# Opening of attention: low parts by VectorE, scores of the first sequence as a small transfer of their own, result seeds in eight transfers

### What does this kernel compute?

```python
def _gate(x, Wsel):
    s = jax.nn.sigmoid(jnp.einsum('bsd,hed->bhse', x, Wsel))
    _, idx = jax.lax.top_k(s, K)
    mask = jax.nn.one_hot(idx, E, dtype=s.dtype).sum(-2)
    return s * mask

def _moe_attn(x, Wq, Wk, Wv, Wo, Wsel_v, Wsel_o):
    q = _rope(jnp.einsum('bsd,hdp->bhsp', x, Wq))
    k = _rope(jnp.einsum('bsd,hdp->bhsp', x, Wk))
    gv = _gate(x, Wsel_v)
    v = jnp.einsum('bsd,bhse,hedp->bhsp', x, gv, Wv)
    att = jax.nn.softmax(jnp.einsum('bhsp,bhtp->bhst', q, k) / np.sqrt(P), axis=-1)
    o = jnp.einsum('bhst,bhtp->bhsp', att, v)
    go = _gate(x, Wsel_o)
    return jnp.einsum('bhsp,bhse,hepd->bsd', o, go, Wo)
...
src = src + _moe_attn(src, Wq, Wk, Wv, Wo, Wsel_v, Wsel_o)
```

### What does the change do?

VectorE computes the low parts of the first sequence and of the first `wqk` and `wv`, and GpSimd no longer does. The gate scores of the first sequence come in a transfer of their own, ahead of the tables and `wv`, and the other seven sequences' scores come later. VectorE's four searches for a maximum stand between its other opening work, not behind it. The transfer of `spread` moves from the first place to one behind `wv`, its conversion on ScalarE behind the high parts of `wv`, and the load of the activation table ahead of the first high part. GpSimd's one transfer of 4096 KB into `acc` becomes eight of 512 KB, issued by SyncE in the iterations of the first pair, each behind the load of the next sequence. TensorE and VectorE wait for `consts_done` in each iteration where they waited once.

```diff
--- before.py
+++ after.py
@@ -972,6 +972,7 @@
...
         tables_loaded, scores_loaded, acc_loaded = sem("tables_loaded"), sem("scores_loaded"), sem("acc_loaded")
+        rank_loaded = sem("rank_loaded")
         top_done, rank_step, gates_done, held = sem("top_done"), sem("rank_step"), sem("gates_done"), sem("held")
@@ -1006,7 +1007,7 @@
...
         def _(sp):
-            for s in (v_psum, s_psum, out_psum, acc_done, vsum_done, og_done, xT_low, gate_step, top_done, rank_step):
+            for s in (v_psum, s_psum, acc_loaded, out_psum, acc_done, vsum_done, og_done, xT_low, gate_step, top_done, rank_step):
                 sp.sem_inc(s, CREDIT)
@@ -1017,7 +1018,7 @@
...
-            def pair(j, more):
+            def pair(j, more, seeds=False):
                 if more:
@@ -1026,26 +1027,37 @@
...
                     load_xT(b + 1)
+                    if seeds:
+                        load_seed(b)
                 if more:
...
                 load_xT(0)
+                if seeds:
+                    load_seed(NB - 1)
+
+            def load_seed(b):
+                sp.wait_ge(acc_loaded, CREDIT + b * 16)
+                sp.sem_inc(held, 1)
+                sp.dma_start(acc[:, bass.ds(b, 1), :, :], d["xT"][bass.ds(b, 1)].rearrange("b p k s -> p b k s")).then_inc(acc_loaded, 16)
...
-            sp.dma_start(vg[:, 0:2, :, :].rearrange("p t e n -> p (t e n)"), d["spread"]).then_inc(consts_loaded, 16)
             load_xT(0)
             load_weights(0, ("wqk",))
+            sp.dma_start(first[:, :], d["first"]).then_inc(rank_loaded, 16)
+            sp.dma_start(scores_in[:, 0:TT, :], d["scores"][0, :, 0, :, :]).then_inc(rank_loaded, 16)
             for n, t in (("sin", sin), ("cos", cos)):
...
             load_weights(0, ("wv",))
-            sp.dma_start(first[:, :], d["first"]).then_inc(scores_loaded, 16)
-            load_scores(0)
+            sp.dma_start(vg[:, 0:2, :, :].rearrange("p t e n -> p (t e n)"), d["spread"]).then_inc(consts_loaded, 16)
+            sp.dma_start(scores_in[:, TT:NB * TT, :], d["scores"][0, :, 1:NB, :, :].rearrange("p b t c -> p (b t) c")).then_inc(scores_loaded, 16)
             load_weights(0, ("wo",))
-            with sp.Fori(0, PAIRS - 1) as j:
-                pair(j, True)
+            pair(0, True, True)
+            with sp.Fori(0, PAIRS - 2) as r:
+                pair(r + 1, True)
             pair(PAIRS - 1, False)
@@ -1144,15 +1156,10 @@
...
             def start():
-                low_wqk(0)
-                low_half(0, "wv", 0)
-                low_half(0, "wv", 1)
                 rank_one(0, 0)
...
                 rank_four(0, 0)
-
-                pool.dma_start(acc[:, :, :, :], d["xT"].rearrange("b p k s -> p b k s")).then_inc(acc_loaded, 16)
@@ -1184,7 +1191,6 @@
...
             pool.memset(out_gate[:, :, :], 0.0).then_inc(zero_done, 1)
-            low_x(0)
             turns(pool, start, batch, pair_start)
@@ -1262,6 +1268,7 @@
...
                 if p == 0:
+                    pe.wait_ge(consts_done, 1)
                     pe.wait_ge(gT_low, it + 1)
@@ -1326,7 +1333,6 @@
...
-            pe.wait_ge(consts_done, 1)
             turns(pe, start, batch)
@@ -1391,10 +1397,12 @@
...
             def start():
-                act.preload_act_table_set("natural_log_exp_and_others")
                 high_wqk(0, None)
...
                 high_half(0, "wv", 1)
+                act.wait_ge(consts_loaded, 16)
+                act.activation(spread[:, :, :].rearrange("p b m -> p (b m)"), vg[:, 0:2, :, :].rearrange("p t e n -> p (t e n)"),
+                               ACT.Copy).then_inc(consts_done, 1)
                 high_qk(0)
@@ -1431,9 +1439,7 @@
...
-            act.wait_ge(consts_loaded, 16)
-            act.activation(spread[:, :, :].rearrange("p b m -> p (b m)"), vg[:, 0:2, :, :].rearrange("p t e n -> p (t e n)"),
-                           ACT.Copy).then_inc(consts_done, 1)
+            act.preload_act_table_set("natural_log_exp_and_others")
             high_x(0)
@@ -1465,6 +1471,7 @@
...
                 if p == 0:
+                    dve.wait_ge(consts_done, 1)
                     dve.wait_ge(gates_done, it + 1)
@@ -1531,17 +1538,28 @@
...
                 if k == 0:
-                    dve.wait_ge(scores_loaded, j * 16 + 32)
+                    dve.wait_ge(scores_loaded, j * 16 + 16)
                 top_of(it, k, (grouped(scores_in[:, bass.ds(b * TT, TT), :]), rank[:, :, :], left[:, :, :], rank[:, :, :])[k])
...
+            def low_start(high, count, low, done):
+                dve.wait_ge(high[0], count)
+                dve.tensor_tensor(low[1], low[0], low[2].bitcast(F32), ALU.subtract).then_inc(done, 1)
+
             def start():
+                low_start((xT_high,), 1, (xT_in[:, :, :], xT[1][:, :, :], xT[0][:, :, :]), xT_low)
+                low_start((w_high["wqk"],), 1, (w_in["wqk"][:], wqk[1][:], wqk[0][:]), w_low["wqk"])
+                dve.wait_ge(rank_loaded, 32)
+                top_of(0, 0, grouped(scores_in[:, 0:TT, :]))
+                top_of(0, 1, rank[:, :, :])
+                low_start((w_high["wv"],), 1, (w_in["wv"][:, 0], wv[1][:, 0], wv[0][:, 0]), w_low["wv"])
+                low_start((w_high["wv"],), 2, (w_in["wv"][:, 1], wv[1][:, 1], wv[0][:, 1]), w_low["wv"])
+                top_of(0, 2, left[:, :, :])
                 dve.wait_ge(tables_loaded, 32)
                 turn_raw(0)
+                top_of(0, 3, rank[:, :, :])
                 swap_halves(0)
...
                 low_qk(0)
-                for k in range(TOPS):
-                    tops(0, 0, 0, k)
@@ -1588,12 +1606,11 @@
...
                     low_qk(it + 1)
-                dve.wait_ge(acc_loaded, 16)
+                dve.wait_ge(acc_loaded, CREDIT + b * 16 + 16)
                 dve.wait_ge(out_psum, CREDIT + it * KD + KD)
...
-            dve.wait_ge(consts_done, 1)
             dve.wait_ge(zero_done, 1)
...

```

### What did one profiled run look like?

The page is one execution under the profiler, slowest core; times in us unless marked ns, Lnnn a source line. Parts: engine busy times, 40 slices in busy tenths (PEclk is TensorE's granted clock), DMA queues, the critical chain, the costliest instruction groups (busy, mean ns, idle before and its releaser), DMA issues. The chain is left out here.

```text
span 4000.8 us, 55127 instructions
## 1 busy us (share of the span) xinstructions
PE 3711.5 (93%) x16048; PEld 2540.9 (64%) x16048; DVE 3238.1 (81%) x3752; ACT 2026.0 (51%) x3758; POOL 2740.5 (68%) x2876
## 2 busy tenths in 40 slices
PE   6999999998579999999999999999999999999786
PEld 3444444443357777777777777777777777777676
DVE  6999989989558787878787878787777878787698
ACT  5666667666344544454444445454445454444443
POOL 4887878777566676676677667667667667766354
PEclk9999999999889999999999999999999999999899
DMA  2110111101130010010001001001001000000111
GB/s 77 53 69 14 61 63 69 42 32 58 37 126 16 10 45 10 16 39 16 10 16 39 16 16 39 10 10 45 16 10 41 14 13 19 11 16 11 34 42 37
DMA packets 53665, 131.91 MB, mean 33 GB/s; under 512 B 4222, under 2 KB 33790, under 8 KB 47072
## 3 DMA queue, kind: packets, MB, share of 16 engines
q1 hardware_dynamic: 52560, 127.02, 8.8%
q0 software_dynamic: 1040, 4.19, 0.3%
HBM read 114.16 MB, written 17.04 MB: 33 GB/s over the span
## 5 line engine op out<-in xcount | busy, mean ns | idle before, releaser
L384 POOL TENSOR_TENSOR state<-state,c_rows 128x1024 f32<-128x1024 f32 x256 | 604.5, 2364 | 218.1 <-DVE state L848 215.8
L1358 ACT ACTIVATE prob<-ps_b,negmax 128x512 f32<-128x512 f32 x512 | 346.1, 686 | 660.4 <-DVE negmax L1477 660.4
L848 DVE TENSOR_TENSOR_SCAN state<-dA,ps_a 128x1024 f32<-128x1024 f32 x256 | 585.0, 2285 | 50.0 <-PE ps_a L524 24.8
L1471 DVE TENSOR_TENSOR vg<-ps_b,gates 128x1024 f32<-128x1024 f32 x256 | 313.4, 1224 | 252.7 <-PE ps_b L1196 237.9
L1085 POOL TENSOR_TENSOR qk_full<-vg 128x512 f32<-128x512 f32 x256 | 329.8, 1288 | 252.8 <-DVE vg L1471 252.8
L715 ACT ACTIVATE dA<-dt,a_neg 128x511 f32<-128x511 f32 x512 | 338.3, 712 | 311.9 <-DVE state L848 310.1
L524 PE MATMUL ps_a<-state,ident 128*128 128x512 f32 x1024 | 482.2, 593 | 0.4 <-POOL state L384 0.4
L1098 POOL TENSOR_TENSOR ogT_low<-prob,ogT_high 128x512 fp32r<-128x512 f32 x256 | 324.4, 1301 | 208.0 <-ACT ogT_high L1391 208.0
L1194 PE MATMUL ps_b<-wv_high,xT_high 128*128 128x512 f32 x1024 | 415.0, 405 | 8.5 <-DVE vg L1471 6.7
L1194 PE MATMUL ps_b<-ogT_high,wo_high 128*128 128x512 f32 x1024 | 411.1, 401 | 11.1 <-DVE ogT_low L1523 10.9
L1196 PE MATMUL ps_b<-ogT_high,wo_low 128*128 128x512 f32 x1024 | 406.2, 397 | 0.0
(11 more groups left out here) (243 smaller groups left out, 8668.7 us busy)
## 6 DMA issues: line engine op xcount, KB each, us to landing
xT<-xT_scratch SPq DMA_DIRECT2D x65, 512.0 KB, 3.3
c_rows<-c_scratch SPq DMA_DIRECT2D x32, 1024.0 KB, 5.3
wv<-in_wv SPq DMA_DIRECT2D x8, 1024.0 KB, 4.9
wo<-in_wo SPq DMA_DIRECT2D x8, 1024.0 KB, 7.0
x_in<-in_x SPq DMA_DIRECT2D x8, 512.0 KB, 4.5
x_a<-in_x SPq DMA_DIRECT2D x8, 512.0 KB, 7.0
x_scratch<-x_a SPq DMA_DIRECT2D x8, 512.0 KB, 2.8
xT_scratch<-x2T SPq DMA_DIRECT2D x8, 512.0 KB, 2.7
```

Of the source, the lines that this page charges most:

```text
L384: pool.tensor_tensor(state, state, c_rows[:, n, :].unsqueeze(1).to_broadcast([P, HALF, S]), ALU.mult).then_inc(hc_done, 1)
L848: dve.tensor_tensor_scan(h[s % RING][:, :, :].rearrange("p c s -> p (c s)"), dA[s % RING][:, :, :].rearrange("p c s -> p (c s)"), ps[:, DB ...
L1358: act.activation(prob[h][:, t, :], ps[:, score_bank(t) + h, :], ACT.Exp, bias=negmax[:, t, h:h + 1], accum_out=total[:, h, t:t + 1]).then_ ...
```

### How fast was the old version?

| what | us |
|---|---|
| median of 3 runs | 4006.93 (4005.36 to 4009.26) |
| span of the profiled execution | 4000.8 |
| stage B: first transfer issued | 1098.92 |
| stage B: first product on TensorE starts | 1108.70 |
| first of 64 additions to `acc` starts | 1177.34 |
| last of 64 additions to `acc` starts | 3721.1 |

### What did the forecast say?

TensorE bounds the steady iterations (busy 40.22 of 40.50 us), so only the opening's chain of dependences could shrink: 11 us from gates plus 6.5 from the next sequence, 17.5 us (0.44%), giving 3989.5 us, range 3984 to 3998.

### Faster or slower?

New time over old: 0.9956, so close to no change.

| what | before | after |
|---|---|---|
| median, us | 4005.36 (4002.44 to 4009.26, 5 runs) | 3988.30 (3984.06 to 3991.92, 5 runs) |
| span of the profiled execution | 4000.8 | 3981.8 |
| stage B: first transfer issued | 1098.92 | 1094.42 |
| first of 64 additions to `acc` | 1177.34 | 1156.73 |
| last of 64 additions | 3721.1 | 3699.5 |

The ratio is 0.9956, with a 95% interval of 0.9943 to 0.9970: faster, by 17.1 us of the medians.

The account below looks back on a forecast made before the run.

Parts of the forecast that it names:

- sooner gates: Opening, first iteration: ready before `qk_low`, the gates let the first gated product start near 1120.5, some 11 us earlier.
- a vanished wait: Opening, ScalarE: the 6.97 us wait for the second sequence falls to 0 to 1 us, a gain of 6.5.
- The search beside the projections: Opening, VectorE: the search for the best experts, begun at 1121.62 before, runs beside the projections; first gated product 11 us earlier.
- The maxima, the exponentials and the value sums follow by about as much: Opening, behind the first gated product: these later steps also come about 11 us earlier.
- Low parts on VectorE, TensorE 3 us sooner, `qk_low` 1.5 sooner: Opening: low parts take about 1.23 us against GpSimd's 2.34; TensorE starts some 3 us earlier, `qk_low` about 1.5.
- The wait for the second sequence: Opening, ScalarE: without the 4096 KB of seeds on the DMA engines, 6.97 us becomes 0 to 1, gaining 6.5.
- The time for the transfers: Opening, DMA: without the seeds, 2.75 MB at 409 GB/s take about 7 us, begun about 11 us earlier.
- The strongest way to the other side: Weights' loads still hold `xT`, GpSimd's sums show a second wait, iterations cost 0.3 us more: about 4009 us; slower 0.02.
- The added waits: Each iteration: extra waits fall where engines already idle; on the adverse side, with the seeds, 0.3 us each, 19 us.

### Why was the prediction right?

The prediction was 3989.5 us, in a range of 3984 to 3998, and 3988.3 was measured. Its sum was 11 us from sooner gates and 6.5 us from a vanished wait, 17.5 in all; the medians gave 17.1, and the timelines 16.1 from stage B's first transfer to its first result. Its steps did not all hold, and the close figure is in part luck: inside the opening the gain from the gates was put 2.6 us too large, and smaller gains that the sum did not hold made up for most of it (0.5 us more of the wait, 0.7 us elsewhere in the opening, 1.0 us between the openings and the medians).

**The main cause.** The opening of attention was a chain in which engines waited for one another, and the change cuts it twice. VectorE looked for the best experts only behind all its other opening work, 22.70 us into the stage; now it does so at 6.31, beside the projections. And the load of the second sequence shared the DMA engines with 4096 KB of seeds, the input sequences from which the result starts; now they come in eight transfers behind it. That takes the time from the stage's first transfer to its first result from 78.42 to 62.31 us. The steady iterations behind it are unchanged (2543.8 and 2542.8 us for 63 of them), so what the first one gains is kept to the end.

**The search beside the projections: right at the first step.** The prediction had the first product with the gates about 11 us sooner, and it was 10.74, without a wait for the gates. The scores' own small transfer is a condition of it: with the scores again in one transfer behind `wv`, the change otherwise whole, the first search came at 12.47 us and the opening took 66.60 us.

**"The maxima, the exponentials and the value sums follow by about as much": wrong.** This is the term that was mis-sized. At the first transposed probabilities 8.44 of the 11 us were left: 0.26 were missing at the first product already, and 2.30 went behind it. While the gates were late, TensorE did the scores and the next values in their shadow; with sooner gates it paces VectorE, whose second product with the gates waits 3.10 us for it. And it had idled 3.35 us ahead of the scores, where before it was 1.57, and did the first 12 steps at half clock (granted clock 0.50), 0.43 us a step in place of 0.23. When extra products kept it at work through that gap, the same work ran at 0.23 us a step from its start, the stretch from the first product to the probabilities took 12.49 us in place of 15.09 (12.79 in the kernel before), and the opening took 59.65 us. So the half clock accounts for the 2.30 us. How soon the clock rises varies by itself: with only the seeds' transfer put back, the second product came 1.25 us sooner than in the changed kernel's profile.

The Trainium skill, "TensorE: Matmul & The Clock Gate", section "What's actually happening", says that an idle array is given 1.2 GHz and a busy one 2.4. The starts 0.43 and 0.23 us apart for 512 columns in these traces agree with those two levels.

**Low parts on VectorE, TensorE 3 us sooner, `qk_low` 1.5 sooner: the first right, the second too large.** TensorE started 6.45 us into the stage where it was 9.78, 3.33 sooner. `qk_low` came only 0.56 sooner (20.99 against 21.55). The high parts of `wv` started at 10.81 us where they started at 11.17, although a transfer of 512 KB had moved from ahead of it to behind it. So the low halves ended only at 14.26, and the rest was lost to the fourth search and a slower addition on the way to `qk_low`. It reached the sum only in part: the first product stands right behind `qk_low`, and a start at 1120.5 was forecast for it, 11.3 us sooner, of which 11 entered the sum and 10.74 were measured. The engine of the low parts is a small part of the gain: with them back on GpSimd, placed around the rank steps, the opening took 63.43 us, 1.12 more, and the median was 3.4 us longer, within the spread of the runs.

**The wait for the second sequence: right.** It fell from 6.97 us to nothing, where 0 to 1 was forecast. The reason given, that the load was held by the seeds, is shown from both sides. With the small seeds alone in the kernel before, the wait fell to 1.51 us and the opening to 70.46 us; part of those 7.96 us is TensorE's clock, which no longer fell during the long wait. With the large transfer put back into the changed kernel the wait was 3.90 us and the opening 65.38. The two parts overlap: alone they are worth 7.96 and 13.04 us of the opening, together 16.11 and not 21.0, in part because behind sooner gates ScalarE asks for the sequence 9.00 us after the weights' issue, where it had been 6.84. The time for the transfers was put too low: from the weights' issue to the landing of the sequence it took 9.1 us, and about 7 were forecast. That did no harm, since ScalarE came to it 12.3 us after that issue. The margin rests in part on the half clock: with 20 extra products at work ahead of the scores, a wait of 0.30 us was back.

**The strongest way to the other side** was that the weights' loads alone still hold the second sequence, that the chain through GpSimd's sums shows a second wait, and that the waits and transfers added to each iteration cost 0.3 us each time, 19 us in all, for 4009 us. That figure does not add up: 4006.9 + 19 with the whole gain of 17.5 taken off is already 4008.4, which leaves nothing for the first two. The first did not happen. A second wait did show, of 3.10 us, but for TensorE. The added waits cost nothing: 63 iterations took 1.0 us less than before, and the seeds landed 4.5 to 9.4 us after issue, long before the additions that need them.

**What stood outside the sum and favoured neither side:** stage B begins anywhere from 1094 to 1104 us into the span in kernels whose stage A is the same. A difference of single spans would have put the change at 19.0 us. The median of the runs and the time inside the stage put it at 17.1 and 16.1.

### What carries over to other kernels?

When a late step is pulled forward, ask what other engines did in its shadow: that work becomes the new pace, and TensorE may do it at half clock if the new order leaves it idle just ahead. A large transfer that is needed late can be cut and queued behind the small ones that are needed soon; here that paid although the total of bytes stayed the same. Measure a change to one stage from that stage's first instruction, for the stages ahead of it can shift by more than the effect.

### What did the runs show of the hardware?

- In the kernel before, the first values began at full clock behind a gap of 1.80 us (granted clock 1.00, 0.23 us a step) and ran their last six steps at half (0.51, 0.43 us a step); after a gap of 1.57 us the scores ran at full clock. In the changed kernel, and in it with 8 extra products ahead of the scores, the values ended at full clock, and after gaps of 3.35 and 3.11 us the scores ran at half (0.50). With the low parts on GpSimd the steps behind a gap of 2.07 us began at full clock and fell to half after three (1.00, then 0.51). So the clock fell in the midst of work too, and the gap just ahead does not tell it alone. How many steps were slow varied between kernels whose gap was the same 3.35 us: 12 in the changed kernel and 7 with the seeds as before.
- A long wait of another engine lowered TensorE's clock as well: in the kernel before, TensorE idled 6.45 us during ScalarE's wait for the second sequence and then worked at a granted clock of 0.50, which with the eight small transfers in place of the large one was 1.00.
- A small operation of GpSimd took longer beside an addition of two SBUF tiles on VectorE. The last step of the gates took 1.19 us during such an addition (1113.41, in the changed kernel) and 0.45 us in the kernel before, where VectorE was idle; the addition itself took 1.47 us and not 1.22. The Trainium skill, "SBUF — State Buffer", section "Who interferes with whom", says that a VectorE instruction with two inputs in SBUF contends with a GpSimd instruction that reads SBUF; these durations agree with it.
